# Expert rows kept by token instead of by choice in a routed expert layer (one Trainium2 core)

### What is the reference?

```python
slot = flat * C + jnp.minimum(pos, C - 1)        # flat: expert of (token, choice)
tok = jnp.arange(T * K) // K
buf = jnp.zeros((E * C, H), x.dtype).at[slot].set(x[tok]).reshape(E, C, H)
g = jnp.einsum('ech,emh->ecm', buf, Wg)
u = jnp.einsum('ech,emh->ecm', buf, Wu)
out = jnp.einsum('ecm,ehm->ech', jax.nn.silu(g) * u, Wd).reshape(E * C, H)
yk = out[slot].reshape(T, K, H)
y = jnp.sum(yk * topk_w[..., None].astype(yk.dtype), axis=1)
return (y + shared).reshape(B, S, H)
```

### Which lines change?

The row of (token t, choice k) in `choice_rows` was k*T + t and becomes t*K + k. The index arithmetic of `g.dst` has the same number of operations. Its constant for slots of choice 0 follows, and the combine's view of the tensor changes from six runs of 1 KB for each partition, 2 MB apart, to one run of 6 KB. Sizes, order and number of transfers, buffers and arithmetic stay.

```diff
-    last = np.where(np.arange(P) == C - 1, OOB, -T).astype(np.float32)[:, None]
+    last = np.where(np.arange(P) == C - 1, OOB, -1).astype(np.float32)[:, None]
...
-            chained(dve.tensor_copy(dtmp[:, 0, :], picked[:, 0, :]))
-            chained(dve.scalar_tensor_tensor(dtmp[:, 0, :], picked[:, 1, :], float(T), dtmp[:, 0, :],
+            chained(dve.tensor_copy(dtmp[:, 0, :], picked[:, 1, :]))
+            chained(dve.scalar_tensor_tensor(dtmp[:, 0, :], picked[:, 0, :], float(K), dtmp[:, 0, :],
                                              ALU.mult, ALU.add))
...
-    kv = g.krows.rearrange("(k n p) d -> p n k d", n=NT, p=P)
+    kv = g.krows.rearrange("(n p k) d -> p n k d", n=NT, p=P)
```

### What does the profiler show before the change?

One profiled execution on the slowest core, in us unless ns is written; L12 is line 12 of the kernel. 1 busy time (PEld: TensorE's weight loads), 2 busy tenths in 40 slices (PEclk: granted clock), 3 DMA queues, 4 the chain that ended last, 5 costly groups with the idle time before them and its releaser, 6 DMA issues. The chain is left out here.

```text
span 1537.8 us, 36415 instructions
## 1 busy us (share of the span) xinstructions
PE 1391.1 (90%) x12869; PEld 982.9 (64%) x12869; DVE 1042.2 (68%) x2205; ACT 814.9 (53%) x1682; POOL 356.1 (23%) x782
## 2 busy tenths in 40 slices
PE   5779999998779999999899999999989797799977
PEld 3434555555647777777686777777768735699953
DVE  7867677764878888888714888888881378422228
ACT  2336565554157878777703878777770127233320
POOL 0145665510201111111110111110101000577730
PEclk9879999999889999999999999999999799799985
DMA  3059898840037655555601766555560520699948
GB/s 103 3 141 220 253 244 227 220 103 13 1 107 144 138 134 136 134 134 138 146 20 26 138 138 139 134 133 138 132 136 17 164 66 1 187 283 289 274 153 289
DMA packets 463450, 215.08 MB, mean 140 GB/s; under 512 B 412131, under 2 KB 434497, under 8 KB 463121
## 3 DMA queue, kind: packets, MB, share of 16 engines
q1 hardware_dynamic: 449040, 175.09, 46.4%
q0 software_dynamic: 12000, 36.90, 8.2%
q10 hardware_dynamic: 2336, 2.16, 0.4%
HBM read 81.97 MB, written 31.52 MB: 74 GB/s over the span
## 5 line engine op out<-in xcount | busy, mean ns | idle before, releaser
L1080 PE MATMUL bank<-a_pt,v_part 128*128 128x128 f16 x3456 | 234.2, 219 | 15.9 <-DMA a_pt<-a_ph 11.7
L1143 ACT ACTIVATE a_ph<-a_p,a_rinv 128x1024 f16<-128x1024 f32 (+7 forms) x256 | 198.7, 777 | 80.3 <-POOL a_rinv L1022 76.1
L762 DVE TENSOR_REDUCE a_qh<-bank 128x1 f16<-128x1024 f32 (+7 forms) x256 | 182.4, 755 | 84.7 <-PE bank L652 82.2
L1080 PEld LDWEIGHTS bank<-a_pt,v_part 128*128 128x128 f16 x3456 | 207.7, 98 | 49.3 <-DVE z_part L1170 7.7
L1151 DVE TENSOR_REDUCE a_negm<-bank 128x1 f32<-128x1024 f32 (+7 forms) x256 | 192.0, 751 | 57.6 <-PE bank L1064 57.4
L1059 PE MATMUL bank<-a_k,a_q 128*128 128x512 f16 (+3 forms) x1152 | 228.6, 326 | 0.2
L750 ACT ACTIVATE a_p<-bank 128x1024 f32<-128x1024 f32 (+7 forms) x256 | 158.0, 650 | 128.9 <-PE bank L707 113.8
L1185 DVE SCALAR_TENSOR_TENSOR a_ph<-a_p,a_rinv,a_ph 128x1024 f16<-128x1024 f32 (+7 forms) x256 | 207.3, 810 | 1.7 <-ACT a_ph L1143 1.7
L1132 ACT ACTIVATE a_p<-bank,a_negm 128x1024 f32<-128x1024 f32 (+7 forms) x256 | 189.5, 740 | 21.6 <-DVE a_negm L1151 21.5
L1022 POOL TENSOR_TENSOR a_rinv<-a_rinv,p_scale 128x1 f32<-128x1 f32 x256 | 48.8, 191 | 612.6 <-DVE a_rinv L1164 612.4
L931 PE MATMUL bank<-x_part,wsplit 128*128 128x512 f16 x768 | 186.0, 379 | 4.1 <-PEq L211 1.8
(11 more groups left out here) (206 smaller groups left out, 2214.8 us busy)
## 6 DMA issues: line engine op xcount, KB each, us to landing
wgu<-in_wgu SPq DMA_DIRECT2D x64, 352.0 KB
choice_rows<-zero POOLq DMA_DIRECT2D x24, 512.0 KB, 4.1
c_rows<-choice_rows SPq DMA_DIRECT2D x16, 768.0 KB, 11.4
wsplit<-w_parts POOLq DMA_DIRECT2D x30, 384.0 KB, 3.9
wd<-in_wd SPq DMA_DIRECT2D x64, 176.0 KB
pw_in<-in_wqkv SPq DMA_DIRECT2D x16, 384.0 KB, 4.2
w_parts<-pw_part SPq DMA_DIRECT2D x16, 384.0 KB, 3.8
a_pt<-a_ph SPq DMA_TRANSPOSE x256, 3.0
```

Of the source, the lines that this page charges most:

```text
L762: dve.tensor_reduce(qh[s][:, i, MC:MC + 1], s1_place(t), AX.X, ALU.max, negate=True).then_inc(m_ready, 1)
L1080: ins = eng.matmul(Z_ps[:, cols], g.vs[par][v_][:, k, :], turned[slot][:, a * blocks[j] + k, :], start=(k == 0 and (v_, a) == PARTS[0]), s ...
L1143: eng.activation(parts[slot][:, 0:w_], probs[slot][:, 0:w_], ACT.Copy, scale=rinv[:, p_, jj:jj + 1]).then_inc(p_hi, 1)
```

### What were the times without the change?

| what | value |
|---|---|
| time, median of three runs | 1540.43 us (1539.98 to 1542.67) |
| the profiled execution's own time | 1539.46 us |
| its span | 1537.8 us |
| PE busy | 1391.1 us (90%) |
| DVE busy | 1042.2 us (68%) |
| ACT busy | 814.9 us (53%) |
| POOL busy | 356.1 us (23%) |
| DMA moved over the span | 215.08 MB |

### What was expected?

The prediction took the last 50 us to be bounded by tile loads at full transfer engines beside a VectorE needing about as long. 1540.4 us less 3 us, mostly waits between tiles, gave 1537.4 us, range 1535.2 to 1541.5 us.

### Faster or slower?

Run time stayed within half a per cent, down by 0.32%.

The changed kernel takes 1535.26 us (median of 14 runs, 1532.89 to 1538.96), the kernel before 1540.12 us (14 runs in the same comparison). The ratio is 0.9968, 95% interval 0.9957 to 0.9978: 4.9 us faster.

What follows compares the result with a forecast made beforehand.

Steps and rivals of the forecast that it cites:

- 2.4 us a tile each: Last 50 us: a tile's load takes 2.4 us at busy transfer engines, and VectorE's weighing and additions 2.4 us.
- VectorE waits 4.5 us between tiles: Last 50 us: of VectorE's 15.3 us of waits for loads, 4.5 us lie between tiles and may go.
- VectorE's own 39 us: End of the kernel: once waits between tiles are gone, VectorE's own work sets the end and limits the gain.
- 4.5 and 0.2 us: Most the change could save: up to 4.5 us of VectorE's waits between tiles, a further 0.2 us from the first tile.
- most but not all: Share of VectorE's waits between tiles expected to go, taken as 3 us off 1540.4 us.
- A gain of 10%: Pace of the tile loads: if 10% faster, VectorE no longer waits between tiles, and up to 4.5 us go.
- The discount: Argument against a large gain: expert weights, packets mostly above 2 KB, moved 297 GB/s for full engines, 1 KB rows 327 GB/s.
- The rival that was built on this comparison: Tile loads: long runs into one partition go slower, 2.7 us a tile, kernel 1544.4 us; slower by over 0.2% had chance 0.12.

Runs made afterwards that it cites:

- 3 KB: Changed kernel with only three of a token's six rows loaded, each used for two choices, all arithmetic kept: 1533.92 us, ratio to before 0.9948.

### Why was the prediction right in its mechanism and too small in its size?

**What bounded the stage, right.** The prediction said that the last 50 us are a load at full transfer engines beside a VectorE that needs about as long, 2.4 us a tile each, and that VectorE waits 4.5 us between tiles. The main cause of the measured 4.9 us is that each packet of the load carries a cost of its own, about 10 ns (worked out below), and runs of 6 KB need a sixth of the packets: in the middle of the stage the transfer engines moved 415 GB/s in place of 361, and VectorE's waits between tiles fell from 4.5 to 0.8 us. With runs of 2 KB the pace was 395 GB/s and the waits were 1.6 us. With rows by token but runs kept at 1 KB the kernel took 1539.86 us, ratio 0.9994 (0.9982 to 1.0005), at 361 GB/s; so the places in DRAM are not the cause. With the old layout and the loads issued from two queues the pace was 355 GB/s; so the single issuing queue did not hold the load back either. A run was one packet in all these kernels, so a cost for each packet and one for each run look alike, and where it arises stays open.

**Where the gain stops, right in kind.** The prediction said that VectorE's own 39 us then set the end, so that no more than 4.5 and 0.2 us could come. VectorE took 39.2 us, one wait of 0.8 us among them, and with only half the bytes loaded it still took 38.5 us. So VectorE is the next limit, but its own work was a little under 39 us (a pair of tiles follows the last after 4.63 us, where the prediction added up 4.8 us), and the stage gained 0.2 us more than the 4.7 us said to be the most.

**The size of the term, wrong.** The prediction took 3 us, "most but not all" of 4.5 us of waits plus 0.2 us for the first tile. The stage gave 4.91 us: 3.7 us of waits between tiles, 0.61 us because the first tile landed sooner, and about 0.6 us, put at nothing in the prediction, because VectorE's operations follow each other more closely. Where it does not wait, its next weighing starts 0.07 us before the recorded end of the last addition (in the changed kernel 1508.34 against 1507.67 plus 0.74 us), and six waits are gone; the ten weighings of a pair themselves took 4.04 in place of 4.05 us.

The step that failed is the pace. A gain of 10% was taken as the good case and then discounted; it was 15%. Nor would 10% have ended the waits between tiles, as the prediction had it: at 395 GB/s, 9% more, 1.6 us of them were left, and at 415 GB/s 0.8 us. The discount came from setting the expert weights' 297 GB/s for full engines against the 1 KB rows' 327 GB/s, as if this compared packet sizes. But the weights shared their window with indirect gathers and scatters, 1330 to 1400 us before:

```profile
q0 software_dynamic: 2577, 5.25, 28.0%
```

So that row mixed two kinds of traffic and could not tell what longer packets do by themselves. The single packets in the traces show it: the weights' packets of 2048 bytes took 84 ns at the quick end (5th percentile) but 105 ns in the mean, while packets of the same size in the load with 2 KB runs took 84 ns in the median and 86 ns in the mean. That the traffic beside them stretched the weights' packets is my reading. The rival that was built on this comparison, long runs slower at 2.7 us a tile, did not happen: the changed load took 2.1 us a tile (11.02 MB in 29 us).

**What one packet costs.** In the middle of the stage, 1496 to 1518 us, the load's single packets took 47 ns with 1024 bytes, 84 ns with 2048 and 234 ns with 6144 (medians). That is 36 to 37 ns for each 1024 bytes and about 10 ns for the packet, an estimate. The rows of the queue give nearly the same. Here is that of the changed kernel:

```profile
DMA packets 2353, 9.13 MB, mean 415 GB/s; under 512 B 256, under 2 KB 992, under 8 KB 2352
q1 hardware_dynamic: 1536, 8.36, 91.9%
```

Engine time for each packet, as share times 16 engines times 22 us over packets, is 210.6 ns at a mean of 5443 bytes; it is 83.2 ns at 1967 bytes with 2 KB runs and 48.9 ns at 1003 bytes with 1 KB runs. A line through the points at 1003 and 5443 bytes has 0.0364 ns a byte and 12 ns for the packet, and gives 84 ns at 1967 bytes. This is an estimate too, as the stores' packets share the engines.

With the loads issued from two queues the pace stayed at 355 GB/s, and the two queues took 55.0% and 54.5% of the same 16 engines. By the same page of the Trainium skill, section "Issuing engines are not separate DMA queues", transfers from different engines end up on the same 16 transfer engines; the trace agrees.

### What carries over to other kernels?

Where a row of the profile shows the transfer engines full, look at bytes over packets on the queue that fills them: here going from 1 KB to 2 KB runs took the pace from 361 to 395 GB/s, and 6 KB runs took it to 415 GB/s, and nearness in DRAM without longer runs brought nothing. Price the change by the waits of the engine that consumes the data: sixteen tiles take 39 us at 2.4 us each and 33 us at 2.1 us, 6 us less, but what counted was that VectorE had 4.5 us of waits between tiles, and that its own 38.5 us come next. A pace read from a window in which another queue moves other traffic is no measure of packet size.

### What was not expected of the hardware?

Six runs of 1 KB 2 MB apart in DRAM cost a partition's load the same as six side by side: 361 GB/s both, and 51.71 and 51.74 us from the last scatter's issue to VectorE's end. The Trainium skill, "DMA: Bandwidth & Descriptors", section "Latency and other measured facts", tells of copies slowed by a pitch of 2 MiB and more between partitions. Here the partitions lie 1 KB apart and only the choices 2 MB, so that case is not this one, and no run here shows it.

VectorE's weighing of a row takes 480 ns in the kernels with runs of 1 or 2 KB and 475 to 476 ns in those with 6 or 3 KB, medians of 80. It made next to nothing of the gain (4.05 and 4.04 us for the ten weighings of a pair of tiles). Whether the traffic or the place of the rows in SBUF does this was not tried.

The issue of a load on SyncE's queue took 2170 ns for 768 runs and 436 ns for 128 (medians), and this did not set the pace: with the old layout and every second load issued from a second queue it fell to 558 ns, and the engines moved 355 GB/s, no more than the 361 GB/s before.
